# First attention: skewed probabilities read back as one overlapping run per row, by SyncE

### Which function is being tuned?

```python
# delta = 64, nh = 16, hs = 8, T = 512
disp = (x @ W_disp).reshape(B, T, nh, bd).transpose(0, 2, 1, 3)
val = (x @ W_val).reshape(B, T, nh, hs).transpose(0, 2, 1, 3)
disp_win, val_win = _windows(disp, delta), _windows(val, delta)
strain = disp_win - disp[:, :, :, None, :]
bond_act = gelu(strain @ W_strain + rel_emb @ W_pos)
damage_act = gelu(strain @ W_dmg + b_dmg)
logits = (bond_act @ W_bond)[..., 0] - 10.0 * sigmoid((damage_act @ W_dmg_out)[..., 0] + b_dmg_out[0])
weights = softmax(where(cmask, logits, -inf))
out = einsum('bntd,bntde->bnte', weights, val_win)   # d: 64 positions
out = out.transpose(0, 2, 1, 3).reshape(B, T, C) @ W_cproj
```

### Which lines change?

A row of the band is read as one run of 64 x 7 + 128 = 576 values instead of eight overlapping pieces of 128, so that head h's 128 values begin at element 64 h of the row in the buffer, and the transposes take them from there. The buffer holds five slots instead of three. The second group's reads are issued by SyncE instead of ScalarE: the first of them between the third and the fourth write, the other three after the fourth write.

```diff
-    SLOTS_IN, TURNED = 3, 3
+    SLOTS_IN, TURNED, RUN = 5, 3, 64 * (H - 1) + P
...
-        band = s.sb(f"{tag}_band", [P, SLOTS_IN, H, P])
+        band = s.sb(f"{tag}_band", [P, SLOTS_IN, RUN])
...
             for half in range(2):
                 src = bass.AP(tensor=scratch.tensor, offset=scratch.offset + slot * TILE + half * 64 * ROW,
-                              ap=[[ROW - 1, 64], [64, H], [1, P]])
-                eng.dma_start(band[64 * half:64 * half + 64, slot % SLOTS_IN, :, :], src)\
+                              ap=[[ROW - 1, 64], [1, RUN]])
+                eng.dma_start(band[64 * half:64 * half + 64, slot % SLOTS_IN, :], src)\
                    .then_inc(banded[slot % SLOTS_IN], 16)
...
             for slot in range(TT):
                 read(sp, slot)
-            for slot in range(TT, 2 * TT):
+            for slot in range(TT, 2 * TT - 1):
                 write(slot)
+            read(sp, TT)
+            write(2 * TT - 1)
+            for slot in range(TT + 1, 2 * TT):
+                read(sp, slot)
...
-                    mm = pe.transpose(PS[:, TURN_BANK + i % 2, bass.ts(hh, P)], band[:, slot % SLOTS_IN, 4 * quad + hh, :],
+                    mm = pe.transpose(PS[:, TURN_BANK + i % 2, bass.ts(hh, P)], band[:, slot % SLOTS_IN, bass.ds(64 * (4 * quad + hh), P)],
                                       C["ident"])
...
-            for slot in range(TT, 2 * TT):
-                read(act, slot)
```

### What does the profiler show before the change?

One profiled execution on the slowest core, in us unless ns is written; L12 is line 12 of the kernel. 1 busy time (PEld: TensorE's weight loads), 2 busy tenths in 40 slices (PEclk: granted clock), 3 DMA queues, 4 the chain that ended last, 5 costly groups with the idle time before them and its releaser, 6 DMA issues. The chain is left out here.

```text
span 633.7 us, 9425 instructions; the slowest of 8 cores (628.2 to 633.7 us)
## 1 busy us (share of the span) xinstructions
PE 527.9 (83%) x3428; PEld 231.4 (37%) x3428; DVE 415.3 (66%) x681; ACT 367.8 (58%) x598; POOL 166.7 (26%) x137
## 2 busy tenths in 40 slices
PE   4855765876888998998999988899999888989785
PEld 2211121333434443443444433222222435654564
DVE  4999899764346764575444546999980575546742
ACT  2999999950433566423632223288887565357634
POOL 2998896900002210000000001010110044305510
PEclk9999897996899999999999999999999998999999
DMA  8500004306395000041333342920000044005300
GB/s 246 201 1 0 1 2 123 78 34 167 90 298 131 16 2 1 15 103 18 106 96 99 106 78 74 306 90 2 2 1 2 0 100 100 1 2 129 72 1 17
DMA packets 26831, 46.11 MB, mean 73 GB/s; under 512 B 2857, under 2 KB 16969, under 8 KB 26274
## 3 DMA queue, kind: packets, MB, share of 16 engines
q1 hardware_dynamic: 18064, 35.99, 19.8%
q10 hardware_dynamic: 8722, 9.53, 6.4%
HBM read 33.89 MB, written 5.33 MB: 62 GB/s over the span
## 5 line engine op out<-in xcount | busy, mean ns | idle before, releaser
L1757 ACT ACTIVATE a_ring<-a_ring 128x3840 f32<-128x3840 f32 (+3 forms) x30 | 101.8, 3453 | 1.9 <-DVE a_ring L1863 1.6
L1659 PE MATMUL PS<-a_ring,w_a_later 128*32 128x464 f32 (+3 forms) x512 | 66.9, 646 | 35.4 <-ACT a_ring L1757 31.9
L1863 DVE SCALAR_TENSOR_TENSOR a_ring<-a_a_pad,a_pos,PS 128x464 f32<-128x464 f32 (+3 forms) x128 | 82.8, 713 | 0.2
L1273 ACT ACTIVATE a_probs<-PS 128x512 f32<-128x512 f32 x128 | 67.0, 605 | 24.7 <-PE PS L1165 23.7
L1333 DVE TENSOR_REDUCE a_mx<-PS 128x2 f32<-128x1024 f32 x64 | 74.3, 1217 | 3.0 <-PE PS L1154 2.8
L574 ACT ACTIVATE m_silu<-PS 128x512 f32<-128x512 f32 x43 | 25.6, 597 | 65.5 <-PE PS L509 65.5
L1559 POOL TENSOR_TENSOR a_ring<-a_d_pad,a_d_own 128x1920 f32<-128x1920 f32 (+3 forms) x14 | 55.2, 3986 | 8.8 <-PE PS L1659 8.8
L664 DVE TENSOR_TENSOR m_prod<-m_silu,PS 128x512 f32<-128x512 f32 x43 | 29.6, 688 | 42.5 <-ACT m_silu L574 32.7
L1559 POOL TENSOR_TENSOR a_ring<-a_d_pad,Y 128x1856 f32<-128x1856 f32 (+3 forms) x12 | 46.3, 3887 | 15.2 <-ACT Y L1740 11.4
L529 PE MATMUL PS<-m_hid,w_m 128*128 128x512 f32 x86 | 43.2, 599 | 3.4 <-DVE m_hid L673 2.4
L509 PE MATMUL PS<-X,w_m 128*128 128x512 f32 x86 | 45.1, 606 | 0.0
(11 more groups left out here) (352 smaller groups left out, 913.6 us busy)
## 6 DMA issues: line engine op xcount, KB each, us to landing
w_m<-m_f_dram SPq DMA_DIRECT2D x1, 4640.0 KB, 18.6
w_f<-f_f_dram SPq DMA_DIRECT2D x1, 4427.0 KB, 15.5
f_crossed<-f_turned_qk SPq DMA_DIRECT2D x32, 128.0 KB, 2.4
w_m<-m_f_dram SPq DMA_DIRECT2D x1, 2692.5 KB, 18.8
m_wide<-m_weights_out ACTq DMA_DIRECT2D x14, 192.0 KB, 3.8
scratch<-a_probs SPq DMA_DIRECT2D x8, 256.0 KB, 2.5
a_band<-scratch SPq DMA_DIRECT2D x8, 256.0 KB, 6.1
a_band<-scratch ACTq DMA_DIRECT2D x8, 256.0 KB, 5.6
```

What stands on the lines that cost most here:

```text
L1273: act.activation(probs[:, step % RING, j, :], PS[:, 4 + v % 3, :], ACT.Exp).then_inc(exped, 1)
L1659: mm = pe.matmul(PS[32 * c:32 * c + 32, bank, t0:], W[wname][:, 32 * k:32 * k + 32], data[:, n % RING, c, t0:], start=(k == 0), stop=(k == 3))
L1757: act.activation(both, both, ACT.Gelu).then_inc(gelu_done, 1)
L1863: m = dve.scalar_tensor_tensor(bond[:, n % RING, c, t0:], a_pad[:, g, d + t0:d + T], pos[:, d:d + 1], PS[:, OWN_A, t0:], ALU.add, ALU.subt ...
```

### How long did it take before?

| | |
|---|---|
| median of 3 runs | 635.65 us |
| the profiled execution's own time | 635.51 us |
| its span on the slowest core | 633.7 us |
| spans of the eight cores | 628.2 to 633.7 us |
| TensorE, VectorE, ScalarE, GpSimd busy | 83%, 66%, 58%, 26% |
| mean granted TensorE clock, by core | 0.960 to 0.971 |
| probability writes, each | 256 KB, 2.5 us to landing (median) |
| band reads by SyncE, each | 256 KB, 6.1 us to landing (median) |
| band reads by ScalarE, each | 256 KB, 5.6 us to landing (median) |

### What happened to the run time?

The kernel now needs 0.6% less time.

The kernel took 632.24 us (median of 15 runs, 628.67 its lowest), the one before 635.74 us on the same chips (15 runs). The ratio is 0.994 with a 95% interval of 0.9918 to 0.9962, that is 2.4 to 5.2 us less. Runs in which some cores were held at a lower clock are left out of the ratios and of the times and mean spans of the experiments, and of a profile with such cores the means are taken over the other four, which are named.

A forecast was written before the change was run, and what follows sets the result against it. Transfers were taken to bound the second half of the first attention. From 635.65 us, 3.8 us off the gap and 1.7 us from the clock, 5.5 us together, gave 630.2 us, range 627.6 to 633.4.

The forecast's parts named there:

- What bounds the stretch: Second half of the first attention: transfers of probabilities to DRAM and back set the pace; all later work shifts with them.
- the lighter reads of the first half: First half of the first attention: reads get lighter too, but ScalarE's gelus set the pace, so nothing was counted.
- The start of the first read: Second half: SyncE issues it after the third write, at about 142.8 us, instead of ScalarE at 143.51.
- The arrival of the first band: Second half: both halves of a read land in 2.5 to 3 us, about 145.7, taking 3.8 us off the gap.
- two savings that the forecast joined: Half-tile read in the second half: 147 KB in 64 runs, not 256 KB in 512; priced together at 2.5 to 3 us.
- The clock: TensorE behind the gap: with 2 us idle instead of 6, eight quads take about 9.2 us, not 10.9; 1.7 us gained.
- The way to the other side: SyncE's queue: few runs spread badly over engines, delaying last write and tiles; about 638 us, no separate chance given.

### Why the time came out inside the range, but by smaller steps

**The main cause: the read back is lighter, and all of the second half waits for it.** Reading the overlapping heads once cuts a half tile (64 tokens, what one read brings) from 256 to 144 KB. With that and the deeper buffer, and ScalarE still issuing the reads, the stretch from ScalarE's table load ahead of the second half's exponentials to the next layer's first router matmul fell from 32.73 to 30.19 us (mean of eight cores): 2.54 of the 3.61 us that the whole change took out. With the issue moved to SyncE alone it fell to 31.57, by 1.16. These means are from one profile each, and a difference of two of them has a standard error of 0.5 to 0.6 us. The spans of the eight cores, averaged over all runs that count, give the same order: 1.8 us less with the lighter read, 0.6 with the issue, 3.5 with both. The lighter read is the larger part by either measure; what the issue adds at the end is not settled. The whole kernel went from 635.74 to 632.24 us, ratio 0.994 (0.9918 to 0.9962).

**What bounds the stretch: right.** The forecast said that the transfers bound the second half and that what is taken out there shifts everything behind it. From the first selection matmul behind the bands to the next layer it took 8.44 us before and after, and the 3.61 us of the stretch agree with the 2.4 to 5.2 us of the whole. It also said that the lighter reads of the first half bring nothing: the table load came at 134.66 us before and 134.74 after.

**The start of the first read: nearly right.** It was to move 0.7 us forward, to just behind the third write; it moved 0.53.

**The arrival of the first band: the step that failed.** Both halves of the first tile were to land 2.5 to 3 us after issue, because a write of 256 KB lands in 2.1 us. It took 3.8 us from the first read's issue to the first turn (3.4 to 4.1 by core). So the band came 2.7 us earlier, not 3.8. Each half of the first tile landed 2.7 to 3.6 us after its own issue, and the second was issued 0.5 us behind the first. On the slowest core after:

```profile
L1508 SPq DMA_DIRECT2D a_band<-scratch x2: 450/524/599, 143.4 to 143.9; - x2
DMA to landing us min/median/max: 3.0/3.2/3.3
```

The write was no measure for the read: over all tiles a 144 KB half tile took 3.4 to 3.7 us in the median, longer than a write of nearly twice the bytes. And the 2.1 us were the median of four writes, of which only the last ran beside reads. The first three and the last, slowest core before:

```profile
DMA to landing us min/median/max: 2.0/2.1/2.1
DMA to landing us min/median/max: 4.3/4.3/4.3
```

On every core before, the last write took 3.2 to 5.1 us where the others took 2.0 to 2.2. So a price for the read was to be taken from a transfer in the same company; what the direction of the transfer adds is not shown, as no read here ran alone. Of the two savings that the forecast joined, bytes and runs, the bytes do most: with 256 KB read in 64 long runs a half tile landed in 5.3 us, with 512 pieces in 5.2 (the same core), and the first turn moved by 0.6 us for the runs and by 1.0 us for the bytes. (The forecast's 147 KB are these 144 KB, counted in thousands of bytes.)

**The clock: right in kind, too large in size.** The eight quads (two per tile, each four transposes) were to take 9.2 us instead of 10.9, with the clock near full. From the first turn to the first gather, the first matmul behind the bands, they took 9.09 us in the mean, but 10.02 before, not 10.9: the 10.9 was the slowest core's, whose stretch was 0.9 us longer than the mean. So the term is 0.93 us and not 1.7. And the clock did not hold everywhere. TensorE was to be idle for 2 us and was idle for about 3 (2.65 to 3.40 by core); on three of eight cores the first eight transposes still took 1.39 to 1.97 us in place of 1.09, and on a fourth the clock fell right behind them. The length of the wait alone did not decide: one core turned its first bands at a granted clock of 0.50 behind 2.90 us of idle, another at 1.00 behind 3.40 us. With 9 more filler matmuls in that wait all eight cores took 1.09 us, first turn to first gather fell to 8.36 us and the stretch to 28.15 us (means of four cores). The Trainium skill, page "TensorE: Matmul & The Clock Gate", section "What's actually happening", says that "the default state is throttled, and activity releases the throttle"; the trace agrees, with a granted clock of 0.50 (half of full speed) behind a gap in which TensorE worked 0.22 of 5.9 us, and of 1.00 where fillers ran through most of it.

**Is the clock the cause, then?** No. Filling the wait of the kernel before with 20 more matmuls, no transfer changed, kept the clock at 1.00 on seven of eight cores and took 1.5 us out of the stretch, with the first turn where it was (14.16 us after the table load, 14.28 before). The earlier arrival, 2.7 us, is the larger part; the clock adds to it.

**The way to the other side did not happen.** Few long runs were to spread badly or to hold up the last write in the one queue. The first turns lay closer together with them (12.3 to 12.7 us after the table load with the lighter read alone, 13.7 to 15.4 before), and the last write was issued 1.1 us behind the first read and landed in 2.9 to 3.6 us, where it had taken 3.2 to 5.1.

The sum of the steps was 5.5 us, and 3.6 came: 1.1 us were missing at the arrival and 0.8 at the clock. The time of 632.24 us lies inside the range of 627.6 to 633.4, 2.0 us above the likeliest.

### What carries over to other kernels?

Where a transfer is waited for in the open, count the bytes of its access pattern before anything else: overlapping pieces can be read once and indexed overlapping in the buffer, and here the transposes took no longer for it (0.60 to 0.66 us for four at the full clock, before and after). Take the landing of a read from a read, and from one with the same transfers beside it. Where cores differ by more than the change brings, take the stretch that it touches from one mark on all of them; the slowest core is no sample, and the whole time could not tell 1.5 us from nothing.

### What did the runs show of the hardware that was not expected?

- **At the same bytes, fewer runs did not shorten the median landing.** A half tile of 256 KB landed in 5.2 us as 512 pieces of 512 bytes and in 5.3 us as 64 runs of 4 KB (core 0, medians of eight). The Trainium skill, page "DMA: Bandwidth & Descriptors", section "Specifications", puts the smallest transfer at line rate at 512 bytes; the medians of this pair agree. What the pieces did bring is scatter and a later first band: the first turn came 12.50 to 13.80 us after ScalarE's table load with them (mean 13.14), 12.43 to 12.62 with the long runs (mean 12.56).
- **The issue of a read does not get cheaper with it.** SyncE was busy for 0.64 us (median) with a read of 512 pieces and for 0.60 us with one of 64 runs, so the six reads of the last three tiles take 3.81 us to issue after the change, and the last is issued 5 us behind the first read. Seen in the profiles before and after:

```profile
L1508 SPq DMA_DIRECT2D a_band<-scratch x8: 573/642/2383, 104.2 to 117.7; - x8
```

```profile
L1508 SPq DMA_DIRECT2D a_band<-scratch x16: 444/596/606, 104.6 to 148.5; - x16
```

(ns, shortest, median and longest, then the starts.) Whether fewer and larger reads would bring the later tiles sooner was not tried.
